# Vectors loaded as rows and turned on TensorE, g spread by a product, and a new order of loads, in a fused attention and FFN kernel

### What is the reference?

```python
z = lambda W, b: x + x @ W.T + b           # per head: q, k1, k2, v1, v2
S1 = einsum('bhnd,bhne->bhde', k1, v1) / n
S2 = einsum('bhnd,bhne->bhde', k2, v2) / n
v1m, v2m = v1.mean(2), v2.mean(2)
S12 = S1 * S2
out = (q @ S1 * v2m) * g1 + S12.sum(2) * g2 + (q @ S2 * v1m) * g3 + (q @ S12) * g4
out = layernorm(out) * ln_g + ln_b
x = layernorm(x + out @ Wo.T + bo)
h = relu(x @ w1[0] + b1[0])
x = layernorm(x + h @ w2[0] + b2[0]) * gamma + beta
```

### Which lines change?

Six vectors (bk1, bk2, ln_g, ln_b, bq, and b1, which makes four rows) are loaded as 9 rows of one tile, and turned into columns by one transpose on TensorE; the four g are loaded as 16 words each, and a product with a 0/1 selection matrix (times the factor that the mask had) spreads them over the 8 partitions of each head. VectorE copies the 13 columns out of PSUM once, and the masks, the biases and the scales read this copy. The load of x of batch 1 is issued right behind that of batch 0. bv and bo are loaded from ScalarE's queue, bv in two rows and not three. The weights of k and v are turned before the third of the eight tiles of the first Gram matrix, where it was the fifth.

```diff
--- before.py
+++ after.py
@@ -76,10 +76,12 @@
         A_kv = sb("A_kv", [128, 5, 128])
         WoT = sb("WoT", [128, 128])
         Wog = sb("Wog", [128, 128])
-        bv_rows = sb("bv_rows", [128, 3, 128])
+        bv_rows = sb("bv_rows", [128, 2, 128])
         nbv_rows = sb("nbv_rows", [128, 2, 128])
-        cols = sb("cols", [128, 4])
-        gcols = sb("gcols", [128, 4])
+        vec_rows = sb("vec_rows", [9, 128])
+        g_cols = sb("g_cols", [HEADS, 4])
+        head_sel = sb("head_sel", [HEADS, 128])
+        cols = sb("cols", [128, 13])
         gmask = sb("gmask", [128, 4, 128])
         lnb_wide = sb("lnb_wide", [128, 128])
         bo_rows = sb("bo_rows", [128, 128])
@@ -87,7 +89,6 @@
         w1_sb = sb("w1_sb", [128, FF])
         w1_hi = sb("w1_hi", [128, FF], f32r)
         w1_lo = sb("w1_lo", [128, FF], f32r)
-        b1_sb = sb("b1_sb", [128, FCH])
         w2_sb = sb("w2_sb", [128, FCH, C])
         b2_rows = sb("b2_rows", [128, C])
         gamma_rows = sb("gamma_rows", [128, C])
@@ -157,10 +158,11 @@
 
         kv_loaded = sem("kv_loaded")
         bv_loaded = sem("bv_loaded")
-        bk_loaded = sem("bk_loaded")
-        ln_loaded = sem("ln_loaded")
+        vec_loaded = sem("vec_loaded")
+        vec_turned = sem("vec_turned")
+        cols_ready = sem("cols_ready")
+        bo_loaded = sem("bo_loaded")
         qo_loaded = sem("qo_loaded")
-        attn_rows = sem("attn_rows")
         ffn_rows = sem("ffn_rows")
         x_loaded = [sem("x_loaded0"), sem("x_loaded1")]
         res_free = [sem("res_free0"), sem("res_free1")]
@@ -367,8 +369,8 @@
             for c in range(first + loops * PERIOD, GROUPS):
                 body(Step(c))
 
-        ATTN_ROWS = 16 * (4 + 1)
-        FFN_ROWS = 16 * 6
+        VECTORS = 16 * (4 + 6)
+        FFN_ROWS = 16 * 5
 
         block = ctx.enter_context(nc.Block())
 
@@ -381,13 +383,12 @@
             for g in range(SEQ_GROUPS):
                 sp.sem_inc(res_free[g], 16)
             load_x(0, 0)
-            for i, v in enumerate((bv1, bv2, bv1)):
-                sp.dma_start(bv_rows[:, i, :], spread(v)).then_inc(bv_loaded, 16)
+            load_x(1, 1)
             for i, g in enumerate((g1, g3, g4, g2)):
-                sp.dma_start(gcols[:, i:i + 1],
-                             g.rearrange("(h o) -> h o", o=1).to_broadcast([HEADS, HEAD])).then_inc(attn_rows, 16)
-            sp.dma_start(AqT[:, C:C + 1], column(bq)).then_inc(attn_rows, 16)
-            load_x(1, 1)
+                sp.dma_start(g_cols[:, i:i + 1], column(g)).then_inc(vec_loaded, 16)
+            for i, v in enumerate((bk1, bk2, ln_g, ln_b, bq)):
+                sp.dma_start(vec_rows[i:i + 1, :], v.rearrange("(o c) -> o c", o=1)).then_inc(vec_loaded, 16)
+            sp.dma_start(vec_rows[5:9, :], b1[0, :].rearrange("(k c) -> k c", c=128)).then_inc(vec_loaded, 16)
 
             def store(b):
                 for g in range(1 if isinstance(b, int) and b == BATCHES - 1 else SEQ_GROUPS):
@@ -429,6 +430,7 @@
 
             pool.memset(ident[:, :], 0.0).then_inc(const_set, 1)
             pool.memset(head_mask[:, :], 1.0).then_inc(const_set, 1)
+            pool.memset(head_sel[:, :], 1.0 / (SEQ * SEQ)).then_inc(const_set, 1)
             pool.wait_ge(const_set, 1)
             pool.affine_select(out=ident[:, :], in_=ident[:, :], compare_op=ALU.not_equal, fill=1.0, base=0,
                                pattern=[[-1, 128]], channel_multiplier=1).then_inc(consts, 1)
@@ -441,23 +443,23 @@
             pool.memset(minus[:, :], -1.0)
             pool.memset(AqT[:, C + 1:XW], 0.0).then_inc(consts, 1)
 
-            pool.wait_ge(const_set, 2)
+            pool.wait_ge(const_set, 3)
             blocks = head_mask[:, :].rearrange("p (h j) -> p h j", j=HEAD)
             pool.affine_select(out=blocks, in_=blocks, compare_op=ALU.is_ge, fill=0.0, base=0,
                                pattern=[[-HEAD, HEADS], [0, HEAD]], channel_multiplier=1).then_inc(const_set, 1)
-            pool.wait_ge(const_set, 3)
+            pool.affine_select(out=head_sel[:, :], in_=head_sel[:, :], compare_op=ALU.is_ge, fill=0.0, base=0,
+                               pattern=[[1, 128]], channel_multiplier=-HEAD).then_inc(const_set, 1)
+            pool.wait_ge(const_set, 5)
             pool.affine_select(out=blocks, in_=blocks, compare_op=ALU.is_ge, fill=0.0, base=HEAD - 1,
-                               pattern=[[HEAD, HEADS], [0, HEAD]], channel_multiplier=-1).then_inc(consts, 1)
+                               pattern=[[HEAD, HEADS], [0, HEAD]], channel_multiplier=-1)
+            pool.affine_select(out=head_sel[:, :], in_=head_sel[:, :], compare_op=ALU.is_ge, fill=0.0, base=HEAD - 1,
+                               pattern=[[-1, 128]], channel_multiplier=HEAD).then_inc(consts, 1)
 
             for i, w in enumerate((Wo, Wq)):
                 pool.dma_start(w_raw[:, 4 + i, :], w[:, :]).then_inc(qo_loaded, 16)
-            for dst, v in ((cols[:, 0:1], bk1), (cols[:, 1:2], bk2)):
-                pool.dma_start(dst, column(v)).then_inc(bk_loaded, 16)
             for dst, v in ((b2_rows, b2[0, :]), (beta_rows, beta), (gamma_rows, gamma)):
                 pool.dma_start(dst[:, :], spread(v)).then_inc(ffn_rows, 16)
             pool.dma_start(w1_sb[:, :], w1[0, :, :]).then_inc(ffn_rows, 16)
-            with nc.allow_non_contiguous_dma(reason="b1 by columns, once"):
-                pool.dma_start(b1_sb[:, :], b1[0, :].rearrange("(k p) -> p k", p=128)).then_inc(ffn_rows, 16)
             pool.dma_start(w2_sb[:, :, :], w2[0, :, :].rearrange("(k p) c -> p k c", p=128)).then_inc(ffn_rows, 16)
             pool.wait_ge(masks_ready, 1)
 
@@ -518,17 +520,18 @@
         def _(act):
             for i, w in enumerate((Wv1, Wv2, Wk1, Wk2)):
                 act.dma_start(w_raw[:, i, :], w[:, :]).then_inc(kv_loaded, 16)
+            for i, v in enumerate((bv1, bv2)):
+                act.dma_start(bv_rows[:, i, :], spread(v)).then_inc(bv_loaded, 16)
+            act.dma_start(bo_rows[:, :], spread(bo)).then_inc(bo_loaded, 16)
 
             act.wait_ge(consts, 2)
             act.activation(warm[:, :], eps_col[:, :], ACT.Sqrt)
-            for dst, v in ((cols[:, 2:3], column(ln_g)), (cols[:, 3:4], column(ln_b)), (bo_rows[:, :], spread(bo))):
-                act.dma_start(dst, v).then_inc(ln_loaded, 16)
             act.activation(spread64[:, :], ones[:, :], ACT.Copy, scale=1.0 / 64)
 
             def output_weights():
 
                 act.wait_ge(consts, 2)
-                act.wait_ge(ln_loaded, 16 * 3)
+                act.wait_ge(cols_ready, 1)
                 act.activation(lnb_wide[:, :], ones[:, :], ACT.Copy, scale=cols[:, 3:4]).then_inc(lnb_ready, 1)
                 act.wait_ge(o_turned, 1)
                 act.activation(WoT[:, :], down_ps[:, 0:128], ACT.Copy).then_inc(WoT_ready, 1)
@@ -587,7 +590,7 @@
             def relu(st, k):
                 n = st.n
                 wait(act, up_done, n * FCH + (k + 1))
-                act.activation(hT[:, k, :], up_ps[k % len(up_ps)][:, :], ACT.Relu, bias=b1_sb[:, k:k + 1]).then_inc(relu_out, 1)
+                act.activation(hT[:, k, :], up_ps[k % len(up_ps)][:, :], ACT.Relu, bias=cols[:, 5 + k:6 + k]).then_inc(relu_out, 1)
 
             def body(st):
                 n, s = st.n, st.s
@@ -670,21 +673,25 @@
 
             dve.wait_ge(consts, 3)
             dve.tensor_tensor(center[:, 0, :], center[:, 0, :], ident[:, :], ALU.add)
-            dve.wait_ge(bv_loaded, 16 * 3)
-            dve.tensor_scalar(nbv_rows[:, :, :], bv_rows[:, 1:3, :], float(SEQ), None, ALU.mult).then_inc(nbv_ready, 1)
+            dve.wait_ge(bv_loaded, 16 * 2)
+            dve.tensor_scalar(nbv_rows[:, 0, :], bv_rows[:, 1, :], float(SEQ), None, ALU.mult)
+            dve.tensor_scalar(nbv_rows[:, 1, :], bv_rows[:, 0, :], float(SEQ), None, ALU.mult).then_inc(nbv_ready, 1)
 
             def factors():
 
-                dve.wait_ge(attn_rows, ATTN_ROWS)
+                dve.wait_ge(vec_turned, 1)
+                dve.tensor_copy(cols[:, :], up_ps[0][:, 0:13]).then_inc(cols_ready, 1)
+                dve.wait_ge(cols_ready, 1)
                 for i in range(4):
-                    dve.tensor_scalar(gmask[:, i, :], head_mask[:, :], gcols[:, i:i + 1], 1.0 / (SEQ * SEQ), ALU.mult, ALU.mult)
+                    dve.tensor_scalar(gmask[:, i, :], head_mask[:, :], cols[:, 9 + i:10 + i], None, ALU.mult)
+                dve.tensor_copy(AqT[:, C:C + 1], cols[:, 4:5])
                 dve.wait_ge(qo_loaded, 16 * 2)
                 dve.tensor_tensor(AqT[:, 0:C], w_raw[:, 5, :], ident[:, :], ALU.add).then_inc(masks_ready, 1)
 
             def u_row():
 
                 dve.wait_ge(u_done, 1)
-                dve.wait_ge(ln_loaded, 16 * 3)
+                dve.wait_ge(bo_loaded, 16)
                 dve.tensor_tensor(u_rows[:, :], up_ps[0][:, 0:C], bo_rows[:, :], ALU.add).then_inc(u_ready, 1)
 
             def stats(of_pair, st, done):
@@ -743,8 +750,6 @@
 
             def s_out(b):
 
```

(16 more changed lines are left out.)

### Where does the old version spend its time?

How to read it: one execution, slowest core, us unless ns; L and a number is a source line. 1 busy time by engine, 2 the same in 40 slices (tenths; PEclk the granted TensorE clock), 3 DMA queues, 4 the chain that set the end, 5 groups by cost and what they waited for, 6 DMA issues and landing times.

```text
span 227.3 us, 4502 instructions
## 1 busy us (share of the span) xinstructions
PE 199.9 (88%) x1387; PEld 182.4 (80%) x1387; DVE 164.8 (72%) x479; ACT 127.3 (56%) x381; POOL 135.0 (59%) x176
## 2 busy tenths in 40 slices
PE   6843776999999899989998999999998999899940
PEld 6833676899989798979897999889997989788640
DVE  0217552687777888688868887789768977797895
ACT  3020232846275857675657655784669375968561
POOL 8500466046469565967496749675787479656231
PEclk9995898899999999999999999999999999999995
DMA  6373030000301040011201030104010101010112
GB/s 148 60 92 128 0 91 5 1 3 1 92 4 42 4 127 16 1 46 63 78 0 46 37 101 0 46 0 138 0 49 1 48 3 46 0 50 0 48 46 92
DMA packets 13361, 9.98 MB, mean 44 GB/s; under 512 B 1744, under 2 KB 11216, under 8 KB 13344
## 3 DMA queue, kind: packets, MB, share of 16 engines
q1 hardware_dynamic: 11920, 8.59, 12.1%
q0 software_dynamic: 416, 0.86, 2.3%
q10 hardware_dynamic: 1008, 0.33, 0.6%
HBM read 5.58 MB, written 4.19 MB: 43 GB/s over the span
## 4 chain that ended last, share of the span: by engine, by line
PE 61%; ACT 13%; DVE 10%; DMA 6%; issue 5%; SPq 2%; ACTq 0%; DVEq 0%
PE down_ps L907 19%; PE prep_ps L907 14%; PE up_ps L907 14%; PE z_ps L907 9%; DMA X<-in_L_attn_x 6%; ACT res L571 4%; DVE st L692 3%; ACT z_sq L549 3%; ACT hT L590 3%; PE turn_ps L1018 2%; PE turn_ps L992 2%; DVE x1T_lo L841 2%; ACT x1T_hi L639 2%; DVE x L697 1%; SPq L387 1%
## 5 line engine op out<-in xcount | busy, mean ns | idle before, releaser
L907 PE MATMUL down_ps<-w_sb,hT 128*128 128x128 f32 x496 | 61.1, 277 | 0.1
L907 PEld LDWEIGHTS down_ps<-w_sb,hT 128*128 128x128 f32 x496 | 58.4, 192 | 1.2 <-DVE y2n L697 0.5
L590 ACT ACTIVATE hT<-up_ps,b_sb 128x512 f32<-128x512 f32 x64 | 41.3, 681 | 2.2 <-PE up_ps L907 1.9
L509 POOL TENSOR_TENSOR x1b<-x,b_rows 128x512 f32<-128x512 f32 x16 | 20.5, 1284 | 22.4 <-DVE x L697 22.4
L907 PE MATMUL up_ps<-x1T_hi,w_hi 128*128 128x512 f32 x64 | 26.7, 418 | 4.3 <-ACT hT L590 4.3
L498 POOL TENSOR_TENSOR xu<-X,u_rows 128x512 f32<-128x512 f32 x16 | 19.4, 1215 | 14.0 <-DVE u_rows L688 14.0
L483 POOL TENSOR_TENSOR y2g<-y2n,gamma_rows 128x512 f32<-128x512 f32 x14 | 18.0, 1283 | 13.5 <-DVE y2n L697 13.5
L571 ACT ACTIVATE res<-y,nb,rstd 128x128 f32<-128x128 f32 x60 | 24.6, 482 | 2.1 <-POOL nb L471 2.1
L907 PE MATMUL up_ps<-x1T_lo,w_hi 128*128 128x512 f32 x64 | 25.3, 396 | 0.0
L907 PE MATMUL up_ps<-x1T_hi,w_lo 128*128 128x512 f32 x64 | 25.2, 395 | 0.0
L549 ACT ACTIVATE z_sq<-z_ps 128x128 f32<-128x128 f32 x64 | 16.9, 272 | 14.2 <-PE z_ps L907 14.0
(11 more groups left out here) (137 smaller groups left out, 436.5 us busy)
## 6 DMA issues: line engine op xcount, KB each, us to landing
X<-in_L_attn_x SPq DMA_DIRECT2D x8, 512.0 KB, 4.0
out<-res SPq DMA_DIRECT2D x15, 256.0 KB, 2.0
w_sb<-in_L_ffn_w POOLq DMA_DIRECT2D x2, 256.0 KB, 12.5
out<-res SPq DMA_DIRECT2D x2, 128.0 KB, 1.9
bv_rows<-in_L_attn_bv SPq DMA_DIRECT2D x3, 64.0 KB, 4.7
w_raw<-in_L_attn_Wv ACTq DMA_DIRECT2D x2, 64.0 KB, 2.8
w_raw<-in_L_attn_Wk ACTq DMA_DIRECT2D x2, 64.0 KB, 4.8
w_raw<-in_L_attn_Wo POOLq DMA_DIRECT2D x1, 64.0 KB, 5.9
```

Source lines behind the costliest of these rows:

```text
L509: pool.tensor_tensor(x1b2[(s + 1) % 2][:, :, :], x1[:, :, :], rows(b2_rows[:, :]), ALU.add).then_inc(x1b2_out, 1)
L590: act.activation(hT[:, k, :], up_ps[k % len(up_ps)][:, :], ACT.Relu, bias=b1_sb[:, k:k + 1]).then_inc(relu_out, 1)
L907: return pe.matmul(o, lhsT, rhs, start=start, stop=stop)
```

### How long did it take before?

| | before |
|---|---|
| time, median of 3 runs | 232.64 us (232.46 to 232.64) |
| the profiled execution: its time, its span | 229.0 us, 227.3 us |
| busy: TensorE, VectorE, GpSimd, ScalarE | 88%, 72%, 59%, 56% |
| chain that ended last: TensorE, ScalarE, VectorE, DMA | 61%, 13%, 10%, 6% |
| TensorE busy, and granted clock, 14.8 to 20.8 us | 0.01 us of 6.00, 0.69 |
| TensorE busy, and granted clock, 20.8 to 24.4 us | 3.60 us of 3.60, 0.56 |
| TensorE busy, and granted clock, 60 to 120 us | 58.77 us of 60.00, 1.00 |

### What was predicted before the run?

The prediction took the start's chain through the late load of x of batch 1 as the bound. The attention matrix 5.6 to 6.9 us earlier, 0.3 us off for weights, was put at 6.2 us: 226.4 us, range 224.6 to 228.8.

### Faster or slower?

The edit saved 3.1% of the run time.

| | before | changed |
|---|---|---|
| time, median of 10 runs each | 230.13 us (229.06 to 233.26) | 224.0 us (221.23 to 225.55) |
| ratio, with its 95% interval | 1 | 0.9692 (0.9633 to 0.9751) |
| the profiled execution: its time, its span | 229.0 us, 227.3 us | 222.8 us, 221.1 us |
| start of the first attention matrix | 24.19 us | 17.52 us |
| TensorE idle ahead of the Gram product of batch 1 | 6.08 us | none |

The kernel is faster by 3.1%: 230.13 x (1 - 0.9692) = 7.1 us, 5.7 to 8.4 by the interval. The medians differ by 6.1 us, the spans of the two profiled executions by 227.3 - 221.1 = 6.2 us. The ratio leaves out runs over 1.5% above the fastest of their kernel, and the profiles are of runs that it keeps, but for that of the order alone. The ten runs of the kernel before include the three that were known before the prediction; the other seven have a median of 229.38 us.

What follows compares the result with a forecast made beforehand.

Steps and rivals of the forecast that it cites:

- the base: The whole kernel's time before the change, from which the forecast took 6.2 us: 232.64 us, the median of three runs.
- the credit: Start of the kernel: issuing the load of x of batch 1 second was to remove TensorE's 6.08 us idle.
- second path: VectorE at the start: vectors turned soon after V_sb ends at 13.04 us; M_sb ready at about 17.5 us.
- The wait for x: Start, SyncE's queue: x of batch 1 lands by 11 us; TensorE starts its Gram product near 15.1 us.
- The two chains behind it: First attention matrix waits for the later of TensorE's Gram product (17.2 to 18.7 us) and VectorE's M_sb (about 17.5 us).
- The early turn of the weights: First Gram matrix: turning k and v at the third tile may wait for their weights; 0.3 us taken off.
- The strongest way to the other side: Vector loads behind x of batch 1 land at 20.3 us, Gram product ends at 26.4: 234.6 us; slower given 0.03.

Runs made afterwards that it cites:

- the order alone: The kernel before with the load of x of batch 1 moved right behind that of batch 0, vectors in their old form: 229.43 us against 229.57 us, ratio 0.9966.

### Why was the prediction wrong in its time and near in its sum?

**The main cause.** In the start of the kernel before, loads of vectors as single words (four g spread to 128 words each, bq as 128 words) stood in SyncE's queue ahead of the load of x of batch 1. That load landed at 20.75 us, and bq itself at about 18.2 us; TensorE was idle 6.08 us. With the vectors as rows (and each g as 16 words), and x still behind all of them, x landed at 14.05 us and the kernel took 221.88 us where the kernel before took 229.57 (ratio 0.9671, 0.9608 to 0.9734). With the five column loads put back, unused, ahead of x, it landed at 18.23 us, and the ratio rose to 0.9897 (0.9857 to 0.9938): about two thirds of the gain gone for 2.5 KB of data. Moving x ahead while the vectors stayed single words gained nothing (ratio 0.9966, 0.9922 to 1.001), since bq was late too. The Trainium skill, in "DMA: Bandwidth & Descriptors", section "Rules for kernel authors", says that a strided or non-contiguous last dimension costs one descriptor per element and should be made contiguous; the columns here, whose last dimension is one word, agree: the five loads of 128 words put back added 720 packets under 512 bytes, 144 each, at the same 2.37 MB.

**What failed: the base.** The prediction took its 6.2 us from 232.64 us, the median of three runs, and came to 226.4 with a lower end of 224.6; the measured median was 224.0. The kernel before took 230.13 us in the median of ten runs, these three among them, and 230.13 - 6.2 = 223.9: the fall itself, 6.1 us between the medians, was near the 6.2. The seven later runs alone have a median of 229.38. The three runs lay at the slow end of a spread of 229.06 to 233.26 us, which the range did not allow for: its lower end lay 1.8 us below the forecast, and the base alone was 2.5 us off. The sign was at hand: the profiled execution, from whose rows the 6.2 us were read, took 229.0 us, and 229.0 - 6.2 = 222.8 is what the profiled execution of the changed kernel took. The runs of the kernel before go with TensorE's mean granted clock: 228.36 and 228.56 us at 0.976, 231.83 to 232.87 us at 0.943 or 0.944. For the three runs themselves no clock is on record, so that it was the clock there too is argued and not shown.

**What failed besides: the credit.** The prediction put the gain down to the order, to x being issued second. With x moved ahead and the vectors left as columns the kernel took 229.43 us, against 229.57; with the vectors as rows and x still last it took 221.88, and the attention matrix even started earlier (15.99 us) than in the changed kernel (17.52). The sum came near all the same, because its second path took the vectors to be turned soon after VectorE's step V_sb, which ends near 13 us, and only their new form brought that. The prediction had no row for that, so the nearness is in part luck.

**The wait for x.** The prediction said that x would land by 11 us, and that TensorE would reach the Gram product of batch 1 near 15.1 us without waiting for it. x landed at 8.1 us, and the product began at 15.38 us, with no wait.

**The two chains behind it.** The prediction put the end of M_sb, the masked matrix on VectorE from which the attention matrix is made, at 17.5 us, and the end of the Gram product between 17.2 and 18.7 us; measured were 17.47 and 17.34 us. The attention matrix started 24.19 - 17.52 = 6.67 us earlier, near the upper end of the 5.6 to 6.9 us that were given. The middle was taken because the pace of the Gram product was left open, and that was a term that could have been settled: its 3.56 us before were run at a granted clock of 0.56 after 6 us of idle, and with TensorE at work until then it takes 1.96 us at a granted clock of 1.00, as the kernel before with 36 unused products in the gap showed. So 1.6 us of the earlier attention matrix is clock, and 20.79 - 15.38 = 5.4 us is the load; a small loss, 0.3 us, comes from M_sb, which now ends after the Gram product and holds the attention matrix. At the span's end 6.2 us were left.

**The early turn of the weights.** For turning the weights of k and v at the third tile and not the fifth, 0.3 us were to be taken off, but 6.2 us is the middle of 5.6 to 6.9 without them; with them it would be near 5.9. TensorE did wait 1.41 us for the weights, but the next wait, for the vectors, took most of this up: with the turn back at the fifth tile the attention matrix started at 17.27 us, against 17.52 us. The wait comes with the new order: with only x moved ahead and the turn at the fifth tile TensorE waited 1.45 us for the same weights, and with the new form, the early turn and x last it didn't wait for them.

**The strongest way to the other side.** The vectors behind x of batch 1 were feared at 20.3 us, by bq's 12.3 us from issue. They landed at 13.10 us, 6.63 us after the last issue. The fear was right for the old form: with only x moved ahead and the vectors left as columns, bq came at about 19.0 us, M_sb at 22.63 us, and the time did not change (ratio 0.9966, 0.9922 to 1.001). What the prediction didn't see is that the form alone would have been enough.

### What carries over to other kernels?

When a load is late, look at what stands ahead of it on its queue in packets, not in bytes: a vector that is wanted as a column is cheaper as a row that TensorE turns. When a wait is removed, work out the next one (here bq for the mask, 2.5 us earlier than x) before crediting the removal; moving x alone changed nothing. Take the base of a forecast from enough runs to know their spread, and let the range hold it.

### What did the runs show of the hardware?

Five loads of 128 single words moved the landing of the transfer behind them from 14.05 to 18.23 us, and the issue itself could be held up. One load of 128 words took SyncE 0.59 us to issue in the kernel before, behind x of one batch, three rows of bv and four such loads; 3.96 us with x of a second batch ahead of it too; and 2.09 us in the run with the old loads put back, behind x of one batch, ten small vector loads and four such loads. The first two of these:

```profile
5.87 0.59 SPq L389 DMA_DIRECT2D AqT<-in_L_attn_bq  x1
7.53 3.96 SPq L390 DMA_DIRECT2D AqT<-in_L_attn_bq  x1
```

What decides how long such an issue is held is not shown.

TensorE's clock cost one product as much as a small wait: after 2.27 us of idle with x late, the granted clock was at 0.50 (1.2 GHz) from 21 us on and the Gram product took 3.68 us; after 1.31 us of idle in the run with x last it took 2.06 us, at a granted clock of 1.00. The Trainium skill, in "TensorE: Matmul & The Clock Gate", section "Part 1: The HAM clock gate", gives these two levels, 1.2 and 2.4 GHz, by how busy TensorE has been; the rows agree on the levels.
